# A graph layer and a routed feed-forward layer: one load slot per page pair, in-place down weights, branch numbers read early

**Profiler page.** One profiled execution on the slowest core, in us unless ns is written; L12 is line 12 of the kernel. 1 busy time (PEld: TensorE's weight loads), 2 busy tenths in 40 slices (PEclk: granted clock), 3 DMA queues, 4 the chain that ended last, 5 costly groups with the idle time before them and its releaser, 6 DMA issues. The chain is left out here.

```text
span 490.1 us, 8504 instructions
## 1 busy us (share of the span) xinstructions
PE 360.4 (74%) x2621; PEld 234.3 (48%) x2621; DVE 341.8 (70%) x765; ACT 242.0 (49%) x461; POOL 161.6 (33%) x165
## 2 busy tenths in 40 slices
PE   0026978999979999999869999837876137796650
PEld 0004555666646666665435555424443126575430
DVE  4799896769968999952048777676887526686640
ACT  1146774667555766652047574339543025455430
POOL 6740160007372839200000000020366705555560
PEclk9999997999989999999979999978888559878975
DMA  6850000699943231100089920000012242444410
GB/s 229 243 16 0 1 1 1 182 287 223 87 150 110 69 104 45 48 3 0 1 162 190 187 30 0 0 4 0 24 66 77 97 135 66 151 154 130 149 78 15
DMA packets 54596, 43.06 MB, mean 88 GB/s; under 512 B 24581, under 2 KB 48763, under 8 KB 54552
## 3 DMA queue, kind: packets, MB, share of 16 engines
q1 hardware_dynamic: 50600, 32.35, 31.0%
q0 software_dynamic: 3952, 10.17, 5.8%
HBM read 19.74 MB, written 20.14 MB: 81 GB/s over the span
## 5 line engine op out<-in xcount | busy, mean ns | idle before, releaser
L284 PE MATMUL h_ps<-at,xhl 128*128 (+1 forms) x800 | 151.4, 339 | 0.1
L323 ACT ACTIVATE at<-build_ps 128x500 f32 (+1 forms) x160 | 103.1, 728 | 58.0 <-PE build_ps L277 57.6
L284 PEld LDWEIGHTS h_ps<-at,xhl 128*128 (+1 forms) x800 | 76.7, 100 | 50.5 <-issue 5.1
L247 DVE TENSOR_TENSOR zoh<-iota,z 128x1008 f16<-128x1008 f16 x80 | 63.5, 794 | 28.1 <-PE build_ps L277 27.8
L247 DVE TENSOR_TENSOR soh<-iota,slo 128x1024 f16<-128x1024 f16 x80 | 74.7, 933 | 0.0
L277 PE MATMUL build_ps<-zoh,soh 128*128 128x126 f16 x640 | 54.4, 232 | 16.4 <-DVE soh L247 12.1
L277 PEld LDWEIGHTS build_ps<-zoh,soh 128*128 128x128 f16 x640 | 44.9, 104 | 30.9 <-DVE soh L247 11.3
L1174 POOL DMA_INDIRECT out_dram<-og,xg x40 | 41.9, 1049 | 43.4 <-DVE og L1328 36.1
L518 POOL TENSOR_SCALAR xs<-xs 128x1024 f32<-128x1024 f32 (+2 forms) x10 | 25.6, 2564 | 60.1 <-ACT xs L594 59.7
L864 PE MATMUL up_ps<-hs,w1s 128*128 128x400 f16 x192 | 35.6, 346 | 6.7 <-DVE hs L945 6.7
L1164 POOL MEMSET four<- 128x128 f16 x1 | 0.2, 204 | 113.2 <-POOLq L805 113.2
(11 more groups left out here) (217 smaller groups left out, 605.0 us busy)
## 6 DMA issues: line engine op xcount, KB each, us to landing
by_expert<-xs SPq DMA_DIRECT2D x1, 7224.0 KB, 35.3
xg<-by_expert SPq DMA_DIRECT2D x20, 259.0 KB, 3.1
xs<-in_L_ffn_W_dram SPq DMA_DIRECT2D x8, 512.0 KB, 4.2
halves<-xs SPq DMA_DIRECT2D x16, 256.0 KB, 3.1
xt<-in_x_dram SPq DMA_DIRECT2D x4, 640.0 KB, 5.2
ew<-halves SPq DMA_DIRECT2D x2, 1024.0 KB, 15.4
ew<-xs SPq DMA_DIRECT2D x1, 2048.0 KB, 20.2
w<-in_L_gnn_W_dram SPq DMA_DIRECT2D x2, 512.0 KB, 7.7
```

What stands on the lines that cost most here:

```text
L247: dve.tensor_tensor(to[:, u].rearrange("p b (i two) -> p b i two", two=2), iota16[:, 0:n].rearrange("p (i two) -> p i two", two=2).unsquee ...
L284: last = pe_.matmul(self.h_ps[:, g % 2, k, 0:GN], xhl[:, bass.ds(t, 1), part, k * P:(k + 1) * P].rearrange("p a b -> p (a b)"), self.at[:, ...
L323: act_.activation(to.rearrange("p t (b r) -> p b t r", r=W), fr.rearrange("p b (t r) -> p b t r", r=W), ACT.Copy).then_inc(self.s_at, 1)
```

**Old kernel.**

| what | before |
|---|---|
| time, median of 3 runs | 490.28 us (489.07 to 494.17) |
| time of the profiled execution | 491.76 us |
| its span | 490.1 us |
| busy: PE, DVE, ACT, POOL | 360.4, 341.8, 242.0, 161.6 us |
| stage 4, last row written to the page buffer to last store issued | 397 to 478 us |
| stage 4, ACT's waits for loaded pages | 49.8 us, 13 times |
| stage 4, POOL's idle time before stores put down to issue | 7.0 us, 23 times, longest 0.3 |
| granted TensorE clock, 408 to 430, 430 to 455, 455 to 478 us | 0.88, 0.83, 0.88 |
| after 478 us | 12.1 us, engines idle |

**Reference program.**

```python
h = (1 + eps) * ln(x) + segment_sum(ln(x)[src], dst)     # graph sum
h = relu(h @ W1 + b1) @ W2 + b2                          # 256 -> 512 -> 256
x = x + batchnorm(h) * gamma + beta                      # over the 3125 nodes
xf = ln(x)
e = argmax(xf @ router_w.T + router_b)                   # one expert for each node
out = x + relu(relu(xf @ W1e[e] + b1e[e]) @ W2e[e] + b2e[e])
```

**Patch.** Each of the 20 page pairs has a slot of its own, laid over two tensors that are no longer in use (`xs`, `yT`); a load waits only for the sixth load before it. The down weights stay in `ew16`: TensorE loads the pages' expert numbers into registers and reads the weights there. VectorE copies only the up weights and bias, 320 columns. The three branch numbers are made earlier and loaded by each engine inside the blocks, and the branch compares the registers. Blocks end without GpSimd's drain. At the end of the second stage the checks of the weights move to its start, and the last down projection is multiplied before the count of breaches.

```diff
-        XSLOTS = 6
+        LOADS = 6
...
-                self.xg = sb("xg", [P, XSLOTS, 2, DW], F32, ctx)
+                room = [v.rearrange("p (j i d) -> p j i d", i=2, d=DW)
+                        for v in (xs[:].rearrange("p t d -> p (t d)")[:, 0:T // 2 * 2 * DW],
+                                  yT[:].rearrange("p k n -> p (k n)")[:, 0:KD * NP // (2 * DW) * 2 * DW])]
+                self.xg = [room[0][:, j] for j in range(T // 2)] + [room[1][:, j] for j in range(PAIRS - T // 2)]
...
-                self.wc = sb("wc", [P, WSLOTS, 2, FWC], F16, ctx)
+                self.wc = sb("wc", [P, WSLOTS, 2, FETCHED], F16, ctx)
...
                 for j in range(PAIRS):
-                    if j >= XSLOTS:
-                        sp.wait_ge(self.s_out[(j - XSLOTS) % OSLOTS], 32 * ((j - XSLOTS) // OSLOTS + 1))
-                    sp.dma_start(self.xg[:, j % XSLOTS], pages_of[:, 2 * j:2 * j + 2, :])\
-                      .then_inc(self.s_in[j % XSLOTS], 16)
+                    if j >= LOADS:
+                        sp.wait_ge(self.s_in[j % LOADS], 16 * (j // LOADS))
+                    sp.dma_start(self.xg[j], pages_of[:, 2 * j:2 * j + 2, :]).then_inc(self.s_in[j % LOADS], 16)
...
+                def experts_of(q):
+                    return nc.values_load_multi_w_load_instructions(
+                        expert[0:1, q:q + 4], engines=[mybir.EngineType.PE], min_val=0, max_val=NE - 1,
+                        skip_runtime_bounds_check_because="an expert is always one of the NE")[1]
...
-                        w = self.wc[:, j % WSLOTS, i, :]
-                        pe_.matmul(to, self.hhi[:, j % 2, i, :], w[:, DHI:DHI + D], start=True, stop=False)
-                        pe_.matmul(to, self.hhi[:, j % 2, i, :], w[:, DLO:DLO + D], start=False, stop=False)
-                        last = pe_.matmul(to, self.hlo[:, j % 2, i, :], w[:, DHI:DHI + D], start=False, stop=True)
+                        hi, lo = (ew16[:, bass.ds(es_[2 * (j % 2) + i], 1), c:c + D].rearrange("p a n -> p (a n)")
+                                  for c in (DHI, DLO))
+                        pe_.matmul(to, self.hhi[:, j % 2, i, :], hi, start=True, stop=False)
+                        pe_.matmul(to, self.hhi[:, j % 2, i, :], lo, start=False, stop=False)
+                        last = pe_.matmul(to, self.hlo[:, j % 2, i, :], hi, start=False, stop=True)
...
-                        vec.wait_ge(self.s_d, j - WSLOTS + 1)
+                        vec.wait_ge(self.s_u, j - WSLOTS + 1)
...
-        everything = nc.values_load(total[0:1, 0:1], min_val=0, max_val=E)
-        with nc.If(everything != E):
+        with nc.If_ne(edges_seen, E):
...
-            block = ctx.enter_context(nc.Block())
+            block = ctx.enter_context(nc.Block(no_gpsimd_drain=True))
...
             def _(sp):
+                sp.wait_ge(s_up, 1)
...
                 down(GROUPS - 2, 0, True)
+                down(GROUPS - 1, 1, True)
                 pe.wait_ge(s_broken, 2)
                 pe_.matmul(up_ps[0:1, 0, 0:2], ones32[:], brokenp[:], start=True, stop=True).then_inc(s_over, 1)
-                down(GROUPS - 1, 1, True)
+                pe.wait_ge(s_breaches, 1)
+                pe.reg_load(breaches[ENG.PE], overflow[0:1, 0:1])
...
-        pages_used = nc.values_load(page_total[0:1, 0:1], min_val=0, max_val=CHUNKS + BAD * (2 * GCH + 2) * P)
-        with nc.If(pages_used > FIRST):
+        with nc.If_cmp(pages_used, FIRST, "IS_GT"):
```

More of the change, by code:

```diff
@@ L118, in sem @@
         return ctx.enter_context(nc.semaphore(name))
+    ENG = mybir.EngineType
+    edges_seen = nc.alloc_registers("edges_seen")
+    breaches = nc.alloc_registers("breaches")
+    pages_used = nc.alloc_registers("pages_used")
     with top:
@@ L309, in pair, with tensor_group @@
                     last.then_inc(self.s_ax, 1)
-            def tensor_group(self, pe, g, split_ready=None):
+            def tensor_group(self, pe, g, split_ready=None, after_first=None):
                 self.pair(pe, g, 0, True, False, split_ready)
+                if after_first is not None:
+                    after_first()
                 with pe.Fori(1, STEPS // 2 - 1) as i:
@@ L407, in gnn_moe_kernel @@
             s_zeroed = sem("pages_zeroed", ctx)
-            block = ctx.enter_context(nc.Block())
+            block = ctx.enter_context(nc.Block(no_gpsimd_drain=True))
             EARLY = 2
+            COUNT_IN = 4
             def self_of(step):
@@ L475, in _ @@
                 sp.wait_ge(s_w, 16 * 9)
+                sp.wait_ge(s_totalled, 1)
+                sp.reg_load(edges_seen[ENG.SP], total[0:1, 0:1])
             @block.gpsimd
@@ L520, in _ @@
                     pool_.tensor_tensor(lo, of, hi, ALU.subtract).then_inc(s_halved, 1)
+                pool.wait_ge(s_totalled, 1)
+                pool.reg_load(edges_seen[ENG.Pool], total[0:1, 0:1])
             @block.tensor
@@ L545, in _, with sum_found @@
                 pe.wait_ge(s_self, KD * len(batches))
-                for g in range(2, GROUPS):
[L547 to L552, removed]
+                def sum_found():
+                    pe.wait_ge(s_found, 1)
+                    pe.wait_ge(one.s_h, KD * (COUNT_IN - 1))
+                    pe_.matmul(one.h_ps[0:1, COUNT_IN % 2, 0, 511:512], foundp[:], ones32[:], start=True, stop=True,
+                               skip_group_check=True).then_inc(s_sum, 1)
+                for g in range(2, GROUPS):
+                    if g == COUNT_IN + 1:
+                        pe.wait_ge(s_totalled, 1)
+                    one.tensor_group(pe, g, None, sum_found if g == COUNT_IN else None)
+                pe.wait_ge(s_totalled, 1)
+                pe.reg_load(edges_seen[ENG.PE], total[0:1, 0:1])
                 one.tensor_group(pe, GROUPS)
@@ L600, in _ @@
                         square_chunk(c)
+                act.wait_ge(s_totalled, 1)
+                act.reg_load(edges_seen[ENG.Activation], total[0:1, 0:1])
             @block.vector
@@ L689, in _ @@
                     split_weights(g - 2)
-                vec.wait_ge(s_sum, 1)
-                dve.tensor_copy(total[:], one.build_ps[0:1, 0, 0, 0:1]).then_inc(s_totalled, 1)
+                    if g == COUNT_IN:
+                        vec.wait_ge(s_sum, 1)
+                        dve.tensor_copy(total[:], one.h_ps[0:1, COUNT_IN % 2, 0, 511:512]).then_inc(s_totalled, 1)
+                vec.wait_ge(s_totalled, 1)
+                vec.reg_load(edges_seen[ENG.DVE], total[0:1, 0:1])
                 one.add(vec, GROUPS - 2)
@@ L737, in gnn_moe_kernel @@
                     s_dve = nc.alloc_semaphore("vector_chain_g")
-                    with nc.Block() as block:
+                    with nc.Block(no_gpsimd_drain=True) as block:
                         @block.gpsimd
@@ L800, in gnn_moe_kernel @@
         C1, C2 = KD * EH, KD * EH + D
-        UHI, ULO, DHI, DLO, UB = 0, KD * EH, 2 * KD * EH, 2 * KD * EH + D, 2 * KD * EH + 2 * D
-        FWC = UB + EH
+        UHI, ULO, UB = 0, KD * EH, 2 * KD * EH
+        FETCHED = UB + EH
+        DHI, DLO = FETCHED, FETCHED + D
+        FWC = DLO + D
         ew16 = sb("ew16", [P, NE, FWC], F16)
@@ L828, in gnn_moe_kernel @@
             s_over = sem("breaks_summed", ctx)
+            s_breaches = sem("breaches_known", ctx)
             s_pad = sem("expert_padding_zeroed", ctx)
             s_fetched = sem("expert_halves_in", ctx)
-            block = ctx.enter_context(nc.Block())
+            block = ctx.enter_context(nc.Block(no_gpsimd_drain=True))
             @block.sync
             def _(sp):
+                sp.wait_ge(s_up, 1)
                 for h, (up_at, down_at) in enumerate(((UHI, DHI), (ULO, DLO))):
@@ L840, in _ @@
                 blank = spare_zeros.bitcast(F16).unsqueeze(1)
[L841 removed]
+                sp.dma_start(ew16[EH:P, :, DHI:FWC], blank[EH:P, :, 0:2 * D].broadcast_to([P - EH, NE, 2 * D]))\
                   .then_inc(s_pad, 16)
[L843 removed]
+                sp.dma_start(ew16[:, :, UB:FETCHED], blank[:, :, 0:EH].broadcast_to([P, NE, EH])).then_inc(s_pad, 16)
                 sp.wait_ge(s_pad, 32)
@@ L850, in _ @@
                 sp.wait_ge(s_fetched, 16 * 8)
+                sp.wait_ge(s_breaches, 1)
+                sp.reg_load(breaches[ENG.SP], overflow[0:1, 0:1])
+            @block.gpsimd
+            def _(pool):
+                pool.wait_ge(s_breaches, 1)
+                pool.reg_load(breaches[ENG.Pool], overflow[0:1, 0:1])
             PRODUCTS = ((0, 0), (0, 1), (1, 0))
@@ L937, in _ @@
                 relu(GROUPS - 1, 1, True)
+                act.wait_ge(s_breaches, 1)
+                act.reg_load(breaches[ENG.Activation], overflow[0:1, 0:1])
             @block.vector
@@ L956, in low_hid, with keep_down @@
                                                  op1=ALU.subtract).then_inc(s_hidlo, 1)
-                def keep(g, u, n):
+                def keep_down(g, u):
                     for f in range(KD):
@@ L963, in keep, with keep_stats @@
```

(80 more changed lines are left out.)

8 lines of the change are left out of this document (4 added, 4 removed).

**After the run.** The kernel now needs 4.9% less time.

| what | before | after |
|---|---|---|
| time, median of the runs on one chip | 492.23 us (489.07 to 494.33) | 467.62 us (466.85 to 470.11) |
| ratio, 95% interval | 1 | 0.9511 (0.9449 to 0.9573) |
| profiled execution: time, span | 491.76, 490.1 us | 470.11, 468.3 us |
| busy: PE, DVE, ACT, POOL | 360.4, 341.8, 242.0, 161.6 us | 354.5, 333.8, 241.6, 162.1 us |

The account below looks back on a forecast made before the run. It took the page stage's circle of store, load and add as the main limit, then the slowest engine. Its sum was 490 - 12 (page stage) - 2 (end of stage 2) - 3 (branches) = 473 us, between 466 and 481.

Parts of the forecast that it names:

- The ring of store and load: Page stage, last 90 us: a slot per pair frees loads from waiting for stores; last store issued 12 us earlier, about 466 us.
- What paces the stage afterwards: Page stage: the slowest engine sets the pace, GpSimd needing 2.7 us a pair, VectorE near; 2.9 us with waits between engines.
- The shorter copies: Page stage, VectorE: two copies of 0.39 us a pair shrink to 320 of 832 columns, about 0.25 us saved a pair.
- The tail: After the last store, 12 us: said to hold most of the three branches' gain, put at 1 us each, numbers early, no drains.
- The end of stage 2: Feed-forward stage's end, 311.1 to 319.5 us: last down projection no longer waits for the breach count; about 2 us go.
- TensorE stopped by register loads: Page stage: 40 register loads and 120 register-address matmuls cost 1 us a page; 4.5 us a pair, end about 503 us.

**Why the prediction was right, and where its terms were off.**

The forecast was 473 us with a range of 466 to 481; 467.62 us were measured. The main cause is the opened ring of the page stage, as forecast: with six load slots put back alone, the stage took 11.3 us more. Two more causes were under-priced or missed: GpSimd's drain at the end of the last block, 6.7 us, and the hold that VectorE's copies have on GpSimd.

The terms are off in both directions, so that the sum came close is in part luck. Between the traces the page stage gave 14.5 us instead of 12, the branches and drains 9.8 instead of 3 (9.5 in the tail, 0.3 ahead of stage 3), the end of stage 2 0.7 instead of 2, and stage 3 took 2.5 that the forecast did not have. The last store was issued by 465.92 us, as forecast (466), but by two errors that cancel: the first store started 3.3 us later than before (411.49 against 408.20), and a pair took 2.72 us instead of the 2.9 that were forecast.

**The ring of store and load, forecast at 12 us.** The step held. With six slots put back alone, the stretch from the last row store to the last output store's issue grew from 72.4 to 83.7 us, and the kernel took 475.3 us. The waits for loads were back too: 48.2 us in 15 waits instead of 23.1 in one. That is 11.3 of the 14.5 us that the page stage gave; the other 3.2 (86.9 against 83.7) come with the rest of the change. With VectorE copying all 832 columns again and TensorE reading the down weights from the copy, the stretch was 77.6 us: beside these the open ring is worth 9.3.

**What paces the stage afterwards, forecast at 2.9 us a pair: GpSimd's stores at 2.7, VectorE near that, and a margin for waits between the engines.** The rule that the slowest engine sets the pace held, and the engine is GpSimd: 40 output stores one after the other in 54.4 us, 2.72 us a pair. The margin was not needed, as behind the first no store waited longer than the 0.3 us that lie between any two. VectorE was not as near as its row suggested. Its instructions of a pair add up to 0.68 + 0.68 + 0.40 + 0.41 + 2 x 0.23 = 2.6 us of listed time, but in the first pairs its adds begin 2.16 us apart (412.69, 414.85): an instruction starts about 0.1 us before the listed end of the one ahead of it, so here the sum of listed durations overstates what VectorE needs.

**The shorter copies, forecast at 0.25 us a pair off VectorE.** The rows of before give 0.48 us if a copy shrinks with its columns, and the forecast did not say why it took half; by the listed means it was 2 x (0.393 - 0.232) = 0.32. The gain for the kernel came by another way. With the copies alone widened to 832 columns again, the first 24 stores on GpSimd took 1.24 us instead of 1.09, and the stretch 3.1 us more; with the reads from the copy too, 1.33 us and 5.3 us more. In the latter run single stores took 2.84 and 2.12 us where the undisturbed ones take 0.96, where VectorE's instructions stand back to back. The Trainium skill, "SBUF — State Buffer", section "Who interferes with whom", says that VectorE's copies in a two-port mode and GpSimd share a pair of ports, whoever comes first blocks the other, and that a DMA issued by GpSimd then waits for its descriptors. The traces agree in kind: the store's issue is what stretches. They do not give the size: the two copies beside the store of 2.84 us last 0.64 us together, and the store is 1.88 us longer than an undisturbed one. Which mode the copies ran in is not in the trace, and what holds the store for the rest is open.

**The tail, forecast among three branches at 1 us each.** This term was mis-sized most: the tail behind the last store's issue went from 11.9 to 2.4 us, 9.5 us where the whole term was 3. With the drain of the last block put back alone it was 9.1 us: the drain costs 6.7 us, in which no data move. The late load of the page number costs 0.4 us. The remaining 2.4 us or so are in the kernel before beside a load of six packets of instructions at the end. In the run with copies and reads put back five such packets came in and the tail was 3.9 us longer than after; with the copies back but TensorE's program as after, none came, and the tail was 2.4 us. So such packets can come in whatever the form of the branch, and here they came with a shorter program of TensorE. That the packets are TensorE's is not named in the trace, and the remaining 2.4 us were not undone by themselves in the kernel before: a late number behind a drain may cost more than either alone. The Trainium skill, "Runtime: NRT & Kernel Launch", section "Instruction fetch mechanics", says that a taken branch to a page of code that is not at hand forces a fetch by DMA before the engine goes on. The packets in the tail agree with it, and the page gives no time for it.

The other two branches gave next to nothing. From VectorE's last add of stage 1 to ScalarE's first instruction of stage 2 it was 3.6 us before and after; ahead of stage 3 VectorE's idle time went from 0.90 to 0.61 us.

**The end of stage 2, forecast at 2 us because the last down projection no longer waits for checks of 2.5 us.** Mis-sized: up to its last statistics, stage 2 became 0.7 us shorter, and with the branch 0.9. The error was to count the length of the checks as TensorE's wait. TensorE was still multiplying the group ahead while they ran, and stood idle for them for only 0.71 us. With the old order put back alone, but the weights' checks left at the start of the stage, the checks took 1.0 us instead of 2.5, TensorE did not wait for them at all, and the stage took 72.0 us against 71.5 to 71.9 in the kernels with the new order.

**What the prediction did not have: stage 3 is 2.5 us longer after,** in all seven traces of the changed kernel and its variants (73.4 to 73.6 us against 70.9). Most of it lies in the last two router products on the chain (start, duration, what), before and then after:

```profile
372.88 1.45 PE l_ps L1544 x4
...
374.54 1.19 PE l_ps L1544 x4
```

```profile
373.55 2.18 PE l_ps L1614 x4
...
376.03 2.22 PE l_ps L1614 x4
```

That is 1.8 us of the 2.5; in the traces of the six variants they take 2.18 and 2.23 to 2.27 us too. The rows put it on TensorE's clock. In the windows around them (width, busy us and instructions of TensorE, granted clock, DMA), before and then after, the granted clock from 373 to 376 us is 0.92, near its upper level of 2.4 GHz, before, and 0.50, its lower level of 1.2 GHz, after:

```profile
373.00:376.00 3.00, 3.00 (x16) 0.92 0.26 88
376.00:379.00 3.00, 0.78 (x8) 1.00 0.25 88
```

```profile
373.00:376.00 3.00, 2.75 (x15) 0.50 0.14 44
376.00:379.00 3.00, 2.80 (x10) 0.66 0.34 124
```

From 367 to 370 us, at a granted clock of 1.00 both times, TensorE was busy for 1.30 us before and for 0.70 after. Why the clock stands at another point there is open, and the other 0.7 us were not followed. The order at the end of stage 2 is not it, but the run that shows this did not bring back the 0.71 us of idle time that TensorE had there in the kernel before, and of that kernel there is one trace.

**TensorE stopped by register loads, the forecast's way to a slower kernel at 503 us.** It did not come: in the first pairs TensorE's transposes follow each other by 2.14 us with the register loads in its stream, under GpSimd's 2.72.

**What to carry to other kernels.**

Where a stage's slots are freed by stores, look in the chain for store, load, compute, store. Here memory that was done with could hold all the loads, which opened that ring, and the next pace was that of the engine whose instructions stood back to back, GpSimd issuing one indirect store every 1.36 us. Read the tail behind the last store as a stage of its own: of a stretch of some us in which no engine is busy and no DMA moves, most was a drain here, and packets of instructions behind it point to a fetch; each can be tried alone. A copy that looks cheap on VectorE can be paid for on GpSimd, so price it by the lengths of GpSimd's instructions that run beside it. And price a wait by the idle time in front of the engine that waits, not by the length of what it waits for.

**What was unexpected in the hardware.**

- The drain of GpSimd at the end of a block took 6.7 us with all its stores landed.
- An indirect store's issue on GpSimd, 0.96 us when undisturbed, took up to 2.84 us while VectorE copied 128 x 832 float16 elements in 0.37 us each, two a pair.
- TensorE's program without the register loads, shorter by some 90 entries, went with five packets of instructions in a tail that was 3.9 us longer.
